# An eight-core attention and int8 gated MLP layer: gate products begin after ten transposed weight units instead of twelve, and one set of products is added on VectorE

## The chip, the cores and the metric

The kernel runs on all 8 cores of one Trainium2 chip. Each core handles one of the 8 batch entries and reads all weights itself. The metric is the device time of the slowest core, in microseconds; less is better.

## The reference

`x` is (8, 256, 1024), the context has the same shape, and there are two gates. Per batch entry, with `t` tokens and `d` features (cut to what matters):

```python
# 1. autocorrelation attention, 8 heads of 128 channels, K = V = ctx
q, k, v = split(layernorm(x)), split(ctx), split(ctx)
corr = ifft(fft(q) * conj(fft(k))).real          # over the 256 positions
w, idx = top_k(corr, 11); w = softmax(w)
out = sum_i w[i] * v[min(idx[i] + pos, 255)]
x = x + tanh(g_xattn) * out
# 2. gated MLP with int8 weights and activations, I = 2752
h = rmsnorm(layernorm(x)) * rmsnorm_weight
q, s = quant(h)                                  # per token, to +-127
Wgq, Wuq = quant_rows(Wg), quant_rows(Wu)        # per row: scale = max|row| / 127
g = silu((q @ Wgq.T) * s * wsg) * ((q @ Wuq.T) * s * wsu)
q2, s2 = quant(g); Wdq = quant_rows(Wd)
x = x + tanh(g_ffn) * (q2 @ Wdq.T) * s2 * wsd
```

## The kernel before

**Engines and queues.** Everything is written by hand: each engine has its own instruction list, in the order of the code, and waits for counters (semaphores) that the others raise. All loads stand in SyncE's list. A load into a room that held something else waits, in that list, until the older contents have been rounded.

**Attention.** It is done in the frequency domain, in two halves of 4 heads (called heads 0 and 1 in the code, `h`), each 128 x 512 words wide per pair of spectra. The last step builds the result of 256 tokens as two products per half, `aggregate(h, t)`, where `t` is the half of the tokens. For `t` = 0 TensorE multiplies four inverse-transform tables with `S1[h]`, the weighted held products that VectorE makes in `weighted(h)`, and then the same four tables with `KS[h]`, the key products that GpSimd makes in `key_products(h)`; all eight matmuls (fp32, 512 columns) add up in one bank. For `t` = 1 it multiplies the tables with `US[h]`, made by GpSimd in `held_products(h)`, and adds one matmul with `S1[h]`. VectorE adds each bank to `x` in `residual(h, t)` and takes its statistics, and after the fourth it computes the norms and the int8 scale of each token (`normalised`, `largest_token`, and a row of tiny operations). ScalarE then rounds the tokens to bytes, TensorE transposes them, ScalarE widens them to bf16 in `qT`.

**Weight units.** The weights come as 30 units. Units 0 to 21 are the gate/up matrices, 128 rows of each in one 1 MB unit (unit 21 is half as large); units 22 to 29 are the down matrix, 1.376 MB each. Each unit passes four engines: VectorE takes the row maxima (L873) and their inverses (L896), GpSimd rounds to int8 (L581; L585 and L587 for the down matrix), TensorE transposes (four int8 packed in a word, L1232), ScalarE widens to bf16 (L684). Every engine has a function `weights(end)` that does its part of all units up to `end`; the numbers that are passed set where in its list the work stands. `READY` is how many units TensorE has transposed when the gate products begin. VectorE is `AHEAD` = 4 units further at that point.

**Gate products.** `gate_up(i)` is 16 bf16 matmuls of 256 columns (L1374) into one of four banks. Two such products form pair `p`, and for each pair VectorE scales the gate half (`gate(p)`, L1091), ScalarE applies silu (L829) and writes the up half out (L833), which frees the bank, and GpSimd multiplies them (L666). After `gate(p)` VectorE takes the maxima up to unit `SCALED[p]`; GpSimd rounds up to `SCALED[p-1]` ahead of its products of pair `p`; TensorE and ScalarE take units up to `TRANSPOSED_BY[p]` within pair `p`. After the last pair (`last_gate`, L1099) the hidden values are quantised and the down products run (L1418).

**Rooms.** `GU_ROOMS` gives each unit its room in SBUF: 0 to 3 are in `raw`, 4 to 7 take space that the attention has left, and are first loaded after an aggregate is finished.

## Time and profile before

| | |
|---|---|
| median of 3 runs | 186.71 us (184.99 to 188.03) |
| the profiled execution | 186.72 us |
| its span on the slowest core (core 4) | 184.2 us, cores 180.4 to 184.2 us |
| busy in the span | TensorE 149.7 us (81%), VectorE 152.1 (83%), ScalarE 111.0 (60%), GpSimd 120.2 (65%) |
| chain that ended last, by engine | TensorE 40%, VectorE 33%, DMA 8%, ScalarE 5%, GpSimd 4% |
| mean granted TensorE clock, 8 cores | 0.906 to 0.929 |

Times in the trace are counted from the first instruction of a core. PE is TensorE, DVE VectorE, ACT ScalarE, POOL GpSimd, SPq SyncE's queue. The chain is followed back from the last instruction, each step to what released it. In a timeline, brackets behind a row give the idle time before it and what ended it.

### The profile page before, as it was taken

How to read it: one execution, taken by the hardware profiler on the slowest of the kernel's cores; microseconds unless marked ns; L12 is line 12 of the kernel's file. 1: busy time of each engine (PE TensorE's matmuls, PEld its weight loads, DVE VectorE, ACT ScalarE, POOL GpSimd, SP SyncE). 2: the span in 40 equal slices, each digit the busy share in tenths (PEclk: the TensorE clock that was granted, in tenths of full speed). 3: DMA queues.
4: the chain of work that ended last, by engine and by line, in shares of the span. 5: the costliest groups of instructions: out<-in, count | busy, mean ns of one | idle time of the engine just before them, and what ended most of it. 6: DMA issues, size and time to landing. Idle time of an engine off the chain costs nothing.

```text
span 184.2 us, 2933 instructions; the slowest of 8 cores (180.4 to 184.2 us)
## 1 busy us (share of the span) xinstructions
PE 149.7 (81%) x1061; PEld 106.5 (58%) x1061; DVE 152.1 (83%) x232; ACT 111.0 (60%) x145; POOL 120.2 (65%) x119
## 2 busy tenths in 40 slices
PE   0374699389797799996069999999999877999993
PEld 0121675147543345442057998999777645789893
DVE  0379989999999985958899779999997899999363
ACT  2054428971429374403189799998579798737560
POOL 1010994649996899990549879999987606068800
PEclk9999789969998789988756999999999999999999
DMA  4999997496954999999976931789998080000131
GB/s 140 262 313 309 341 354 247 123 351 221 297 123 153 333 287 325 308 299 319 327 272 207 301 147 35 277 305 311 304 311 300 10 299 4 0 4 28 32 114 57
DMA packets 8780, 40.28 MB, mean 219 GB/s; under 512 B 1346, under 2 KB 3522, under 8 KB 5056
## 3 DMA queue, kind: packets, MB, share of 16 engines
q1 hardware_dynamic: 8768, 40.11, 67.5%
q8 instruction: 8, 0.13, 0.3%
q14 instruction: 4, 0.03, 0.1%
HBM read 37.49 MB, written 1.05 MB: 209 GB/s over the span
## 4 chain that ended last, share of the span: by engine, by line
PE 40%; DVE 33%; DMA 8%; issue 6%; ACT 5%; POOL 4%; SPq 2%; DVEq 0%; POOLq 0%
DVE am L873 13%; PE work L1418 11%; PE work L1374 7%; DMA raw<-in_wgu 4%; PE work L1317 4%; DMA xl<-in_x 4%; PE work L1281 3%; PE work L1301 3%; PE slots L1232 3%; DVE region L1091 3%; POOL stage L581 2%; PE work L1313 2%; DVE region L1162 2%; PE work L1250 2%; DVE region L1118 2%
## 5 line engine op out<-in xcount | busy, mean ns | idle before, releaser
L684 ACT ACTIVATE wT<-slots 128x2048 bf16<-128x2048 int8 (+1 forms) x22 | 40.0, 1857 | 16.1 <-PE slots L1232 16.1
L873 DVE TENSOR_REDUCE am<-raw 128x2 f32<-128x2050 f32 (+2 forms) x20 | 47.4, 2372 | 1.6 <-DMA raw<-in_wgu 0.8
L581 POOL TENSOR_SCALAR stage<-raw,rw 128x1024 int8<-128x1024 f32 x31 | 34.3, 1120 | 13.9 <-DVE rw L896 13.3
L1374 PE MATMUL work<-region,wT 128*128 128x256 bf16 (+1 forms) x352 | 42.2, 278 | 1.1 <-ACT region L833 1.1
L1374 PEld LDWEIGHTS work<-region,wT 128*128 128x128 bf16 (+1 forms) x352 | 34.9, 100 | 6.7 <-ACT region L833 1.9
L1418 PE MATMUL work<-region 128*128 128x128 bf16 x352 | 24.0, 220 | 1.3 <-ACT region L846 1.3
L1418 PEld LDWEIGHTS work<-region 128*128 128x128 bf16 x352 | 20.6, 98 | 4.7 <-ACT region L846 2.3
L873 DVE TENSOR_REDUCE am<-region 128x2 f32<-128x2050 f32 (+1 forms) x9 | 22.7, 2520 | 0.1
L1250 PE MATMUL work<-region,const 128*128 128x512 f32 x28 | 14.6, 665 | 9.6 <-DMA const<-in_fwd 7.5
L733 ACT ACTIVATE region<-work 128x512 f32<-128x512 f32 x14 | 8.2, 595 | 16.9 <-PE work L1250 12.4
L695 ACT ACTIVATE region<-slots 128x2048 bf16<-128x2048 int8 x8 | 15.0, 1871 | 5.5 <-PE slots L1238 5.5
L585 POOL TENSOR_SCALAR stage<-raw,rw 128x2560 int8<-128x2560 f32 x5 | 12.0, 2398 | 9.0 <-DVE rw L899 9.0
L1232 PE MATMUL slots<-ident,stage 128*128 128x128 f32 x86 | 14.2, 292 | 3.7 <-POOL stage L581 3.7
L666 POOL TENSOR_TENSOR region<-region 128x256 f32<-128x256 f32 x20 | 14.6, 744 | 2.9 <-ACT region L833 2.8
L829 ACT ACTIVATE region<-region,am 128x256 f32<-128x256 f32 (+1 forms) x22 | 11.8, 536 | 6.7 <-DVE region L1091 5.2
L1232 PEld LDWEIGHTS slots<-ident,stage 128*128 128x128 f32 x86 | 10.9, 150 | 8.4 <-issue 3.3
L1250 PEld LDWEIGHTS work<-region,const 128*128 128x128 f32 x28 | 5.6, 214 | 16.2 <-DMA const<-in_fwd 7.5
L581 POOL TENSOR_SCALAR stage<-region,rw 128x1024 int8<-128x1024 f32 x12 | 13.3, 1122 | 0.2 <-DVE rw L896 0.2
L585 POOL TENSOR_SCALAR stage<-region,rw 128x2560 int8<-128x2560 f32 x3 | 7.2, 2397 | 7.3 <-DVE rw L899 7.2
L1301 PE MATMUL work<-region,const 128*128 128x512 f32 x16 | 10.7, 830 | 0.6 <-ACT region L777 0.6
L833 ACT ACTIVATE region<-work,am 128x256 f32<-128x256 f32 x20 | 10.5, 527 | 0.0
L1171 DVE SCALAR_TENSOR_TENSOR region<-work,cols,const 128x128 f32<-128x128 f32 x16 | 5.0, 347 | 5.5 <-ACT const L733 3.6
(126 smaller groups left out, 252.6 us busy)
## 6 DMA issues: line engine op xcount, KB each, us to landing
raw<-in_wgu SPq DMA_DIRECT2D x15, 1024.0 KB, 9.9
raw<-in_wd SPq DMA_DIRECT2D x5, 1376.0 KB, 7.6
region<-in_wgu SPq DMA_DIRECT2D x6, 1024.0 KB, 12.6
region<-in_wd SPq DMA_DIRECT2D x3, 1376.0 KB, 10.0
region<-in_ctx SPq DMA_DIRECT2D x2, 512.0 KB, 7.4
xl<-in_x SPq DMA_DIRECT2D x2, 512.0 KB, 7.7
region<-region SPq DMA_DIRECT2D x4, 256.0 KB, 3.6
out<-xl SPq DMA_DIRECT2D x7, 128.0 KB, 1.8
```

The source lines that it names most:

```text
L581: pool.tensor_scalar(to[:, g * D:(g + 1) * D], raw_gu(u)[:, g, :], rw[:, u, g:g + 1], QMAX, ALU.mult, ALU.mult).then_inc(rounded_by_pool, 1)
L585: pool.tensor_scalar(to[:, 0:WD_PACKED], src[:, 0:WD_PACKED], rw[:, u, 0:1], 1.0, ALU.mult, ALU.mult).then_inc(rounded_by_pool, 1)
L666: pool.tensor_tensor(hidden_tile(i), hidden_tile(i), gs[p % 2][:, i % 2, :], ALU.mult).then_inc(hidden_done, 1)
L684: act.activation(wT[:, u % WT_SLOTS].rearrange("p g (b e) n -> p (g b) e n", e=QUAD)[:, 0:blocks], slot_bytes(at, 0, blocks), ACT.Copy).th ...
L695: act.activation(quads[:, 0:4], slot_bytes(at, 0, 4), ACT.Copy).then_inc(slot_free, 1)
L829: act.activation(t, t, ACT.Silu, scale=am[0:n, i, 0:1]).then_inc(silu_done, 1)
L873: dve.tensor_reduce(am[:, u, 0:n], src, AX_X, ALU.max, apply_absolute_value=True).then_inc(row_max_done, 1)
L1232: mm = pe.transpose(dst[:, b, :], words[:, b * P:(b + 1) * P], ident[:, :])
L1250: filled(pe.matmul(use(name, h, i), table(first, i), src[:, i, :], start=True, stop=True), name, h, i)
L1301: filled(pe.matmul(use("wf", h, i), table(C_FWD, i % 2), WT[:, i // 2, :], start=True, stop=True), "wf", h, i)
L1374: mm = pe.matmul(bank[0:n, g * L:(g + 1) * L], w, qT[:, k, :], start=(k == 0), stop=(k == NK - 1))
L1418: mm = pe.matmul(work[:, b, t * P:(t + 1) * P], q2[0:n, i, t * P:(t + 1) * P], wdT[j % WDT_SLOTS][0:n, i, :], start=(i == 0), stop=(i == N ...
```

## The change

Four things, in one edit.

1. In `aggregate(1, 0)` the four matmuls with `S1[1]` are gone. VectorE adds `S1[1]` to `KS[1]` beforehand, in two operations of 128 x 1024 words, and TensorE multiplies the sum. The first half (`h` = 0) keeps its eight matmuls.
2. In `aggregate(h, 1)` the matmul with `S1[h]` comes first and the four with `US[h]` after it.
3. Units 10 and 11 move from ahead of the token norms to after them on VectorE and GpSimd, and from ahead of the first gate product to behind the first and second on TensorE. Unit 8's rounding moves behind the products of half 1 on GpSimd. In the tables `SCALED` and `TRANSPOSED_BY` everything that follows stands about one unit later.
4. Rooms: units 14, 15, 16 go to 6, 7, 0 instead of 0, 6, 7.

```diff
-GU_ROOMS = [0, 1, 2, 3, 0, 1, 2, 3, 0, 1, 4, 5, 2, 3, 0, 6, 7, 1, 4, 5, 2, 3]
+GU_ROOMS = [0, 1, 2, 3, 0, 1, 2, 3, 0, 1, 4, 5, 2, 3, 6, 7, 0, 1, 4, 5, 2, 3]
-READY = 12
+READY = 10
 AHEAD = 4
-SCALED = [17, 19, 20, 22, 23, 24, 25, 26, 26, 26, 26]
-TRANSPOSED_BY = [14, 16, 17, 19, 20, 21, 22, 23, 23, 23, 24]
+SCALED = [16, 17, 19, 20, 22, 23, 24, 25, 26, 26, 26]
+TRANSPOSED_BY = [12, 14, 16, 17, 19, 20, 22, 23, 23, 23, 24]
@@ GpSimd
-            weights(9)
+            weights(8)
             key_products(1)
             held_products(1)
@@ VectorE
             weights(10)
             weighted(1)
+            for k in range(2):
+                dve.wait_ge(weighted_done, 2 + k + 1)
+                dve.wait_ge(key_prod_done, 2 + k + 1)
+                dve.tensor_tensor(KS[1][:, k], KS[1][:, k], S1[1][:, k], ALU.add).then_inc(joined_done, 1)
             residual(0, 1)
-            weights(READY)
@@ TensorE, aggregate(h, t)
                 if t == 0:
+                    if h == 0:
+                        for j in range(4):
+                            pe.wait_ge(weighted_done, j // 2 + 1)
+                            pe.matmul(bank, table(C_AGG, j), S1[h][:, j // 2, j % 2, :], start=(j == 0), stop=False)
                     for j in range(4):
-                        pe.wait_ge(weighted_done, 2 * h + j // 2 + 1)
-                        pe.matmul(bank, table(C_AGG, j), S1[h][:, j // 2, j % 2, :], start=(j == 0), stop=False)
-                    for j in range(4):
-                        pe.wait_ge(key_prod_done, 2 * h + j // 2 + 1)
-                        mm = pe.matmul(bank, table(C_AGG, j), KS[h][:, j // 2, j % 2, :], start=False, stop=(j == 3))
+                        if h == 0:
+                            pe.wait_ge(key_prod_done, j // 2 + 1)
+                        else:
+                            pe.wait_ge(joined_done, j // 2 + 1)
+                        mm = pe.matmul(bank, table(C_AGG, j), KS[h][:, j // 2, j % 2, :], start=(h == 1 and j == 0), stop=(j == 3))
                 else:
+                    pe.wait_ge(weighted_done, 2 * h + 2)
+                    pe.matmul(bank, const[:, C_SUM:C_SUM + P], S1[h][:, 1, 0, :], start=True, stop=False)
                     for j in range(4):
                         pe.wait_ge(held_prod_done, 2 * h + j // 2 + 1)
-                        pe.matmul(bank, table(C_AGG, j), US[h][:, j // 2, j % 2, :], start=(j == 0), stop=False)
-                    mm = pe.matmul(bank, const[:, C_SUM:C_SUM + P], S1[h][:, 1, 0, :], start=False, stop=True)
+                        mm = pe.matmul(bank, table(C_AGG, j), US[h][:, j // 2, j % 2, :], start=False, stop=(j == 3))
@@ TensorE
             aggregate(0, 1)
-            weights(9)
+            weights(8)
             aggregate(1, 0)
             aggregate(1, 1)
             weights(Q_AFTER)
```

On TensorE, from `aggregate(0, 1)` to the first gate product, it was in the kernel before (L1310 multiplies `S1`, L1313 `KS`, L1317 `US`, L1318 is the single matmul, L1357 the tokens' transposes):

```order
L1317 MATMUL work<-region,const 128x512 x4
L1318 MATMUL work<-region,const 128x512
L1232 MATMUL slots<-ident,stage 128x128 x8
L1310 MATMUL work<-region,const 128x512 x4
L1313 MATMUL work<-region,const 128x512 x4
L1317 MATMUL work<-region,const 128x512 x4
L1318 MATMUL work<-region,const 128x512
L1232 MATMUL slots<-ident,stage 128x128 x4
L1357 MATMUL slots<-ident,region 128x128 x4
L1324 MATMUL work<-ident,cols 128x128 x2
L1232 MATMUL slots<-ident,stage 128x128 x8
L1374 MATMUL work<-region,wT 128x256 x16
```

and is now (L1321 is `KS`, L1324 the single matmul, L1327 `US`, L1366 the tokens):

```order
L1324 MATMUL work<-region,const 128x512
L1327 MATMUL work<-region,const 128x512 x4
L1236 MATMUL slots<-ident,stage 128x128 x4
L1321 MATMUL work<-region,const 128x512 x4
L1324 MATMUL work<-region,const 128x512
L1327 MATMUL work<-region,const 128x512 x4
L1236 MATMUL slots<-ident,stage 128x128 x8
L1366 MATMUL slots<-ident,region 128x128 x4
L1333 MATMUL work<-ident,cols 128x128 x2
L1383 MATMUL work<-region,wT 128x256 x16
```

Four matmuls of 512 columns are gone between the aggregates, one unit's four transposes have moved behind them, and the eight transposes ahead of the first gate product now stand behind the first and the second.

On VectorE, from `weighted(1)` to the first two residuals that follow, it was

```order
L992 TENSOR_TENSOR region<-region,work 128x1024 x2
L1001 SCALAR_TENSOR_TENSOR xl<-work,tanhs,xl 128x512
L1005 BN_STATS bn<-xl 128x6
L873 TENSOR_REDUCE am<-region 128x2
L896 RECIPROCAL rw<-am 128x2
L873 TENSOR_REDUCE am<-region 128x2
L896 RECIPROCAL rw<-am 128x2
L1001 SCALAR_TENSOR_TENSOR xl<-work,tanhs,xl 128x512
```

and is now

```order
L993 TENSOR_TENSOR region<-region,work 128x1024 x2
L1046 TENSOR_TENSOR region<-region 128x1024 x2
L1002 SCALAR_TENSOR_TENSOR xl<-work,tanhs,xl 128x512
L1006 BN_STATS bn<-xl 128x6
L1002 SCALAR_TENSOR_TENSOR xl<-work,tanhs,xl 128x512
```

The two additions (L1046) have come in, and the maxima of units 10 and 11 are gone from here.

On GpSimd, around the key and held products of half 1 (L615 and L622 before, L616 and L623 now), it was

```order
L581 TENSOR_SCALAR stage<-raw,rw 128x1024 x4
L615 TENSOR_TENSOR region<-region 128x1024 x2
L622 TENSOR_TENSOR region<-region 128x1024 x2
L650 MEMSET region 128x2 x2
L581 TENSOR_SCALAR stage<-raw,rw 128x1024 x2
L581 TENSOR_SCALAR stage<-region,rw 128x1024 x4
L654 TENSOR_TENSOR cols<-cols,minus_half 128x2
```

and is now

```order
L582 TENSOR_SCALAR stage<-raw,rw 128x1024 x2
L616 TENSOR_TENSOR region<-region 128x1024 x2
L623 TENSOR_TENSOR region<-region 128x1024 x2
L651 MEMSET region 128x2 x2
L582 TENSOR_SCALAR stage<-raw,rw 128x1024 x4
L655 TENSOR_TENSOR cols<-cols,minus_half 128x2
```

Each unit is two roundings: unit 8 has moved behind the products, and units 10 and 11 (`region`, x4) have moved behind the norms.

## Rows read from the trace of the kernel before

**Rows 1.** The chain that ended last, core 4: start us, us, what

```profile
72.53 3.44 PE work L1310 x8
75.96 4.16 PE work L1313 x8
80.12 4.20 PE work L1317 x8
84.32 1.06 PE work L1318 x2
...
96.94 3.21 PE work L1374 x16
...
100.59 1.75 PE work L1374 x16
102.34 0.44 PE slots L1232 x4
```

**Rows 2.** Timeline of VectorE, core 4, 66 to 92: start us, us

```profile
67.50 2.35 DVE L992 TENSOR_TENSOR region<-region,work 128x1024 f32<-128x1024 f32 x2 [0.53 <-PE work L1301]
71.77 0.75 DVE L1001 SCALAR_TENSOR_TENSOR xl<-work,tanhs,xl 128x512 f32<-128x512 f32 x1 [1.91 <-PE work L1318]
...
87.42 1.27 DVE L1052 SCALAR_TENSOR_TENSOR region<-xl,cols,region 128x1024 f32<-128x1024 f32 x1
...
91.90 2.28 DVE L873 TENSOR_REDUCE am<-raw 128x2 f32<-128x2050 f32 x1
```

**Rows 3.** Timeline of GpSimd, core 4, 60 to 91

```profile
62.37 2.21 POOL L581 TENSOR_SCALAR stage<-raw,rw 128x1024 int8<-128x1024 f32 x2 [0.56 <-PE slots L1232]
...
66.93 4.68 POOL L615 TENSOR_TENSOR region<-region 128x1024 f32<-128x1024 f32 x2
71.55 4.69 POOL L622 TENSOR_TENSOR region<-region 128x1024 f32<-128x1024 f32 x2
...
87.59 1.68 POOL L654 TENSOR_TENSOR cols<-cols,minus_half 128x2 f32<-128x2 f32 x1 [4.71 <-DVE cols L1051]
```

**Rows 4.** Timelines of VectorE and GpSimd, core 2, 80 to 82

```profile
81.10 1.69 DVE L1052 SCALAR_TENSOR_TENSOR region<-xl,cols,region 128x1024 f32<-128x1024 f32 x1
...
81.66 2.12 POOL L581 TENSOR_SCALAR stage<-region,rw 128x1024 int8<-128x1024 f32 x1
```

**Rows 5.** Timeline of ScalarE, core 4

```profile
65.67 0.60 ACT L733 ACTIVATE region<-work 128x512 f32<-128x512 f32 x1 [1.11 <-PE work L1301]
...
103.16 0.51 ACT L829 ACTIVATE region<-region,am 128x256 f32<-128x256 f32 x1 [1.26 <-DVE region L1091]
...
108.21 0.52 ACT L829 ACTIVATE region<-region,am 128x256 f32<-128x256 f32 x1
...
113.25 0.55 ACT L829 ACTIVATE region<-region,am 128x256 f32<-128x256 f32 x1
```

**Rows 6.** Timeline of VectorE, core 4, gates of pairs 0 to 3 and 9, last gates

```profile
102.43 0.69 DVE L1091 TENSOR_TENSOR region<-work,region 128x512 f32<-128x512 f32 x1 [0.88 <-PE work L1374]
...
106.81 0.69 DVE L1091 TENSOR_TENSOR region<-work,region 128x512 f32<-128x512 f32 x1 [1.29 <-PE work L1374]
...
112.23 0.69 DVE L1091 TENSOR_TENSOR region<-work,region 128x512 f32<-128x512 f32 x1
...
115.26 0.69 DVE L1091 TENSOR_TENSOR region<-work,region 128x512 f32<-128x512 f32 x1
...
139.56 0.69 DVE L1091 TENSOR_TENSOR region<-work,region 128x512 f32<-128x512 f32 x1 [0.79 <-PE work L1374]
...
141.81 0.43 DVE L1099 TENSOR_TENSOR region<-work,region 128x256 f32<-128x256 f32 x1
...
143.67 0.42 DVE L1099 TENSOR_TENSOR region<-work,region 64x256 f32<-64x256 f32 x1 [0.38 <-PE work L1374]
```

**Rows 7.** GpSimd, core 4: first gated product of pair 1

```profile
109.20 1.50 POOL L666 TENSOR_TENSOR region<-region 128x256 f32<-128x256 f32 x2 [1.30 <-ACT region L833]
```

**Rows 8.** A stretch of core 4: busy us by engine, then clock, DMA share, GB/s

```profile
96.00:99.00 3.00, 3.00 (x15) 2.04 (x14) 2.93 (x4) 3.00 (x4) 2.83 (x3) 0.50 0.24 57
```

More of the change, by code:

```diff
@@ L347, in program @@
         weighted_done = sem("weighted_done")
+        joined_done = sem("joined_done")
         held_prod_done = sem("held_prod_done")
```

## The prediction

> **What bounds the kernel now.** I read the chain that ended last first, since every engine is busy between 60% and 83% of the span and that settles nothing. At the end of the attention the chain is TensorE's own list: four matmuls with `S1` in 3.44 us, four with `KS` in 4.16, four with `US` in 4.20 and the single one in 1.06, without a gap, ending at 85.38 [rows 1]. From there it goes through VectorE's norms, ScalarE's rounding and the tokens' transposes to the first gate product at 96.94. The next view is VectorE's timeline in the gate stage. Gate 0 starts at 102.43 after 0.88 us of waiting for TensorE, gate 1 at 106.81 after 1.29, and from gate 1 to the last gates, 35.0 us later, the only wait is 0.79 us at gate 9 [rows 6]. So the gate stage goes at VectorE's pace, with the maxima as its load. ScalarE and GpSimd are nearly full too: ScalarE starts pair 1 at 108.21 and pair 2 at 113.25 without idle time between [rows 5]. The change therefore trades two stages: it shortens TensorE's list in the first and puts two units (10 and 11) on VectorE, GpSimd and ScalarE in the second.
>
> **Part 1: the aggregates.** Four matmuls go, 3.44 us. Unit 7's and 8's eight transposes between the aggregates become four; at 0.44 us a unit [rows 1], that is 0.44 us more. TensorE could end at 85.38 - 3.88 = 81.5, and part of the remaining matmuls would come before the point from which four take 4.16 instead of 3.44 (another 0.7 us). All of that needs the sums in time. VectorE ends `weighted(1)` at 67.50 + 2.35 = 69.85 and then sat idle for 1.91 us until 71.77 [rows 2], so there is room for 128 x 1024 additions of some 1.2 us each. But GpSimd must first have made the key products. It can start them earlier than at 66.93: unit 7's rounding ends at 62.37 + 2.21 = 64.58, and the last spectrum they read is written out at 65.67 + 0.60 = 66.27 [rows 3, 5]. Two products in 4.68 end at 70.95, and the held products are queued right behind them.
>
> Here is the cost that I take to be real. An addition reads two operands in SBUF, and so does L1052. In the trace L1052 and GpSimd shut each other out. It takes 1.27 us with GpSimd idle at its start [rows 2]; on core 2 it was issued at 81.10 into a rounding that ended at about 81.7, and took 1.69, ending at 82.79. The next rounding, issued at 81.66, took 2.12 instead of its usual 1.1, ending at 83.78 [rows 4]. On core 4 GpSimd's power at 87.59, issued into L1052's 1.27 us, took 1.68 and ended 0.6 us after L1052 [rows 2, 3]. So VectorE waits for the running GpSimd instruction, goes ahead of the next one, and holds that one up for some 1.1 us.
>
> The Trainium skill says the same of this pair (SBUF — State Buffer, "SBUF: two separate sides"): a VectorE operation with two SBUF inputs and a GpSimd operation take the shared port pair as an exclusive lock, whoever starts first, for the whole instruction. By that rule the addition is the kind of work that should not be put beside GpSimd's products; the trace agrees, with 1.69 and 2.12 us for operations of 1.27 and 1.1.
>
> Worked through: addition 0 is issued at 69.9, waits for the second key product and runs from 70.95 to 72.05. The first held product has by then waited 1.1 us; I take it to go next and to end at 72.05 + 2.24 = 74.3. Addition 1 waits for it and ends at 74.3 + 1.1 = 75.4. TensorE, ready at about 72.1, does its first two matmuls and waits from 73.9 to 75.5. The last two take 2 x 1.04, to 77.6, and the five of `aggregate(1, 1)` 5.26 [rows 1], to 82.85. The second held product, at 75.4 + 2.24 = 77.65, is needed at 80.7. So TensorE ends 2.5 us earlier than at 85.38. No row shows which engine wins when one has waited and the other has its next instruction ready. If VectorE keeps the port, addition 1 ends at 73.2, TensorE never waits and ends at 80.85, 4.5 us earlier. I take 2.5, since the rows show each engine going first after it has waited, and keep both ends.
>
> The single matmul that now comes first costs the same in either place. Unit 8's rounding and unit 9's, behind the held products, end at about 82.3, or 83.4 if L1052 gets in between; the powers are needed at some 85.1. Nothing there is on the path. Rooms: unit 16 is now loaded when unit 8 has been rounded, some 80 instead of 72, and unit 18 at some 92 instead of 81; VectorE needs them after 105. Moving the loads costs nothing as long as this margin of over 10 us stands. Unit 24 has the smallest one: it needs unit 19 rounded, near 121.7, against a need at about 133.4.
>
> **Part 2: the token norms.** They hold no moved work and shift whole. VectorE's four maxima start 2.5 us earlier than at 91.90 [rows 2], with units 10 to 13 in place of 12 to 15, and gate product 0 too, since it waits for `qT`. TensorE no longer has eight transposes to do ahead of it, but they filled the wait for `qT`; behind products 0 and 1 the first costs 0.44 us before gate 0, exactly as unit 12's did. Gate 0 thus comes 2.5 us earlier, at 99.9.
>
> **Part 3: the gate stage, counted from gate 0.** One unit with its gate is 115.26 - 112.23 = 3.03 us, two units with a gate 112.23 - 106.81 = 5.42 [rows 6]; a unit alone is 2.4. Now gate 0 is followed by units 14 and 15: gate 1 at 5.42 instead of 4.38 (before, one unit, and 1.29 of it waiting, which is now filled). Gate 2 stands at 8.45, gate 3 at 13.87, gate 4 at 16.90 if nothing holds it up. ScalarE: pair 1 begins at 5.42 + 0.73 = 6.15 (102.43 to 103.16), pair 2 after 113.25 - 108.21 = 5.04 more, at 11.19 [rows 5]. GpSimd's products of pair 2 begin about 1.0 us after that (109.20 against 108.21) and take 1.50 [rows 5, 7], to 13.7; only then does it round unit 17, 2.2 us, to 15.9. TensorE, with gate product 8 done by then, transposes 17, and does product 9 in 1.75: gate 4 at 17.95, 1.05 us late. From the same sums units 18, 20 and 22 come just in time for the gates 5 to 7.
> From gate 1 to the last gates VectorE had 35.0 us with 0.79 idle, for units 17 to 25. It now has one more: 35.0 - 0.79 + 2.4 + 1.05 = 37.7. With the 5.42 ahead, `last_gate(20)` comes at 43.1 instead of 39.4. From there to the second last gate it was 1.86 with 0.38 of waiting, now 1.48 [rows 6]: 44.6 instead of 41.24. The stage is 3.35 us longer.
> All that follows (hidden maximum, quantising, down products) hangs on that last gate on VectorE and on ScalarE alike and moves with it. Units 22 to 29 keep their order there, and GpSimd's unit 25 ends about 46.8, where TensorE needs it at about 47.2.
>
> **Sum.** -2.5 + 3.35 = +0.85 us on the profiled 186.72, which is the median of the runs (186.71): **187.5**. Nearly all of what the aggregates give, VectorE gives back, as the two units were taken from a place where it waited for TensorE and put into one where TensorE waits for it.
>
> **Rivals.** *The additions are not split by the held product* (VectorE keeps the port, or the products come so early that it makes no difference): -4.5 + 3.35 gives 185.6. For it: VectorE's next instruction is ready at once; against it: on core 2 the operation that had waited went next. *The gate stage takes the two units for nothing*, because the 0.88 us at gate 0 goes too and GpSimd is never late: stage +1.4, with -4.5 to -2.5 upstream, 183.6 to 185.6. Against it: it needs ScalarE's pair 2 a full microsecond earlier than its own rows allow. *The gates start cold*, which would make it slower. TensorE's clock was granted at 0.50, its lower level of 1.2 GHz, from 96 to 99 [rows 8], and gate product 0 took 3.21 us instead of 1.75 [rows 1]. Before, eight transposes kept the engine busy ahead of it; now it has nothing to do until `qT` is there. If the full clock comes back only after product 1, that one and a unit's transposes cost 1.5 + 0.4 more, and gate 0 with everything after it is 1.9 us later: 189.4. It decides if product 1 on the slowest core still runs at over 3 us. Should GpSimd also be late once more, at gate 6 as at gate 4, another 1.05 gives 190.5. *The change doesn't do what it says* would be units 10 and 11 ending up as what product 10 waits for; they are transposed behind products 0 and 1, so it gets no chance of its own.
>
> **How the numbers follow.** Chances: forecast 0.48; no split 0.24; two units for nothing 0.09; cold start 0.19, a third of it with the second GpSimd wait. A measurement of this kernel tells about 2% (3.7 us) from no change, so the bounds are 183.0 and 190.4. Only the cold start with the second GpSimd wait (a third of 0.19) lies above, and only part of the two units for nothing below, with the scatter of the runs: faster 0.06, same 0.87, slower 0.07. Runs of one kernel differ by some 1 us to either side, and the range takes in the first rival and most of the cold start: 184.5 to 189.4.
>
> **What would show it.** Addition 1 ending near 75.4 and over 1.2 us long, with TensorE idle 1.6 us before the second pair of `KS` matmuls (right), or ending by 73.3 (first rival). `aggregate(1, 1)` ending at about 82.9. Gate 0 about 2.5 us earlier than 102.43; gate 4 waiting about 1 us for TensorE, and TensorE there for a rounding; `last_gate(20)` 43 us after gate 0. I am wrong if VectorE shows idle time in the gate stage that these sums don't have, or if a maximum waits for a DMA.

## The result, and the profile after

The changed kernel took 188.49 us, the median of four runs (188.21 to 189.74), against 186.05 for the kernel before on the same chip: a ratio of 1.013 [1.008, 1.017]. That is 1.3% slower, within the 2% that counts as no change, and on the slower side of it; 187.5 had been forecast, in a range of 184.5 to 189.4. The profiled execution took 188.21 with a span of 185.8 on core 2 (before 186.72 and 184.2). In some executions of every kernel the cores of a die show a lower mean granted clock (0.80 to 0.89) and take some per cent longer; such executions, and such cores of a profiled one, are left out of the ratios and readings here.

From the page of the changed kernel: busy time, share and instructions of each engine.

```profile
PE 148.6 (80%) x1053; PEld 105.6 (57%) x1053; DVE 156.9 (84%) x234; ACT 111.3 (60%) x145; POOL 122.2 (66%) x119
```

Beside the slowest core before, the other engines' work hardly moved, and VectorE's busy time grew to 156.9 us from 152.1. The two additions alone are recorded at 6.47 us, and about 4.1 of it is time in which an addition was recorded as running but stood still (the pair takes 2.36 alone, as experiment 3 will show). VectorE, core 2, from `weighted(1)` to the second residual, as start and duration in us:

```profile
66.74 2.35 DVE L993 TENSOR_TENSOR region<-region,work 128x1024 f32<-128x1024 f32 x2
69.41 6.47 DVE L1046 TENSOR_TENSOR region<-region 128x1024 f32<-128x1024 f32 x2 [0.31 <-POOL region L616]
75.81 0.74 DVE L1002 SCALAR_TENSOR_TENSOR xl<-work,tanhs,xl 128x512 f32<-128x512 f32 x1
```

GpSimd on the same core, key products (L616) and held products (L623):

```profile
64.53 4.68 POOL L616 TENSOR_TENSOR region<-region 128x1024 f32<-128x1024 f32 x2
69.17 5.63 POOL L623 TENSOR_TENSOR region<-region 128x1024 f32<-128x1024 f32 x2
```

And TensorE, the `KS` matmuls, which need the sums:

```profile
72.75 5.18 PE L1321 MATMUL work<-region,const 128*128 128x512 f32 x8 [2.56 <-DVE region L1046]
77.76 1.02 PE L1324 MATMUL work<-region,const 128*128 128x512 f32 x2
78.62 3.60 PE L1327 MATMUL work<-region,const 128*128 128x512 f32 x8
```

Two additions took 6.47 us, a pair of held products 5.63 instead of 4.69 [rows 3], and TensorE waited 2.56. The wait had a second price: from 73 to 75 us the granted clock was 0.50, and the four `KS` matmuls (eight records) took 5.18 us without a gap. Four such matmuls take 3.60 at the full clock.

```profile
73.00:75.00 2.00, 2.00 (x3) 0.89 (x4) 2.00 (x1) 0.00 (x0) 2.00 (x4) 0.50 0.99 295
```

(The columns are busy us of TensorE, its weight load, VectorE, ScalarE and GpSimd, then the granted clock, the DMA share and GB/s.) On core 0 the order is plainer, since the two instructions are shown apart there: VectorE's two additions, then GpSimd's last key and first held product.

```profile
68.96 2.01 DVE L1046 TENSOR_TENSOR region<-region 128x1024 f32<-128x1024 f32 x1 [0.31 <-DVE region L993]
70.89 3.37 DVE L1046 TENSOR_TENSOR region<-region 128x1024 f32<-128x1024 f32 x1
```

```profile
67.53 2.36 POOL L616 TENSOR_TENSOR region<-region 128x1024 f32<-128x1024 f32 x1
69.85 3.34 POOL L623 TENSOR_TENSOR region<-region 128x1024 f32<-128x1024 f32 x1
```

Addition 0 begins at 68.96, stands until the key product ends at 69.89, and ends at 70.97. The held product issued at 69.85 is recorded at 3.34 us and ends at 73.2: it stood still for addition 0 and then ran. Addition 1, ready at 70.89, stood for it and ended at 74.26. The two engines take turns, on all eight cores. On cores 1 and 2 both additions met a held product; on the other six only the second did, and TensorE waited 1.13 to 1.25 us ahead of the second `KS` pair and then ran at its full clock (1.98 us for the four records of that pair).

All the same the aggregates ended earlier, at 82.22 on core 2. The place where it is lost again is the gates' start. TensorE, core 2, the first of the tokens' transposes, then gate product 0 (16 matmuls), unit 10's transposes, product 1, and product 2:

```profile
90.12 0.66 PE L1366 MATMUL slots<-ident,region 128*128 128x128 f32 x2 [7.03 <-ACT region L813]
...
93.88 3.57 PE L1383 MATMUL work<-region,wT 128*128 128x256 bf16 x16 [1.69 <-ACT region L818]
97.24 1.06 PE L1236 MATMUL slots<-ident,stage 128*128 128x128 f32 x4
98.09 2.65 PE L1383 MATMUL work<-region,wT 128*128 128x256 bf16 x16
...
101.02 1.91 PE L1383 MATMUL work<-region,wT 128*128 128x256 bf16 x16
```

The same core in stretches:

```profile
86.00:90.00 4.00, 0.00 (x0) 0.00 (x0) 3.54 (x12) 1.51 (x3) 1.18 (x3) 0.50 0.53 215
90.00:94.00 4.00, 1.90 (x7) 1.14 (x8) 3.93 (x5) 3.22 (x4) 2.34 (x3) 0.50 0.00 0
94.00:98.00 4.00, 4.00 (x20) 3.10 (x19) 3.97 (x3) 1.29 (x2) 3.83 (x4) 0.50 0.81 262
98.00:101.00 3.00, 3.00 (x22) 2.42 (x21) 0.61 (x3) 0.00 (x0) 2.70 (x3) 0.73 0.97 298
```

The clock was down at 0.50 before the gates: TensorE had been idle for 7.03 us during the norms. It then did a few transposes and was idle for another 1.69 us ahead of product 0, where eight transposes stood before. Product 0 runs wholly at a granted clock of 0.50 (1.2 GHz) in 3.57 us, the transposes behind it take 1.06 instead of 0.60, product 1 2.65 instead of 1.91. In the kernel before, the same core had product 0 half as cold, and gate 0 without a wait:

```profile
95.82 2.34 PE L1374 MATMUL work<-region,wT 128*128 128x256 bf16 x16
```

```profile
100.44 0.69 DVE L1091 TENSOR_TENSOR region<-work,region 128x512 f32<-128x512 f32 x1
```

What VectorE makes of the change, core 2: gate 0, gate 4, and the last two gates.

```profile
100.84 0.69 DVE L1095 TENSOR_TENSOR region<-work,region 128x512 f32<-128x512 f32 x1 [2.36 <-PE work L1383]
...
119.02 0.69 DVE L1095 TENSOR_TENSOR region<-work,region 128x512 f32<-128x512 f32 x1 [0.94 <-PE work L1383]
...
143.92 0.41 DVE L1103 TENSOR_TENSOR region<-work,region 128x256 f32<-128x256 f32 x1
...
145.32 0.40 DVE L1103 TENSOR_TENSOR region<-work,region 64x256 f32<-64x256 f32 x1
```

One core can mislead, since the cores come out of the attention up to 3 us apart. The mean of all eight, worked out from the same rows on each core (us from the core's start; the first maximum after the norms marks their end):

| | before | after | difference |
|---|---|---|---|
| `weighted(1)` starts | 66.57 | 66.80 | +0.23 |
| aggregates end | 83.96 | 81.19 | -2.77 |
| norms end | 90.48 | 87.94 | -2.54 |
| gate product 0 takes | 2.49 | 3.54 | +1.05 |
| VectorE's wait at gate 0 | 0.28 | 2.15 | +1.87 |
| gate 0 starts | 100.39 | 99.72 | -0.67 |
| gate 0 to `last_gate(20)` | 39.36 | 43.10 | +3.74 |
| `last_gate(20)` to `last_gate(21)` | 1.86 | 1.39 | -0.47 |
| from there to the end | 40.47 | 40.47 | 0 |
| span | 182.09 | 184.69 | +2.60 |

So -2.54 up to the end of the norms, +1.87 at the gates' start, +3.27 in the gate stage: +2.60 us.

Not all of the -2.77 is the change's doing. In the profiled execution of the kernel before, TensorE's clock was granted at 0.81 from 78 to 84 us on all eight cores, and on each of them the eight `US` records (the four matmuls with `US[1]`) took 4.38 us. In experiment 11 the same instructions of the same kernel ran on another chip at a clock of 1.00, and took 3.60 on all eight cores. Core 4 before, then core 0 in experiment 11:

```profile
78.00:82.00 4.00, 4.00 (x9) 1.63 (x8) 1.69 (x4) 0.00 (x0) 4.00 (x5) 0.81 1.02 311
```

```profile
78.00:82.00 4.00, 4.00 (x10) 1.71 (x9) 2.82 (x5) 0.00 (x0) 4.00 (x4) 1.00 1.04 330
```

Counted from the start of `weighted(1)`, so that a core's late arrival falls out, the aggregates end after 17.40 us in the mean before, after 16.15 in experiment 11, and after 14.39 in the changed kernel, where the `US` records took 3.60 on all cores. Of the 3.0 us between the first and the last, some 1.8 go with the change and some 1.2 with the lower clock in the first of these traces. What lowered it there is not known.

### The profile page after: what moved, and what is told of

Read it like the earlier page. It is cut to its first block, busy times and chain, and to the rows that moved or that the text cites. A ratio compares the mean times of both kernels' runs of the same rounds, so it can differ in the third digit from the quotient of the medians.

```text
span 185.8 us, 2921 instructions; the slowest of 8 cores (183.6 to 185.8 us)
## 1 busy us (share of the span) xinstructions
PE 148.6 (80%) x1053; PEld 105.6 (57%) x1053; DVE 156.9 (84%) x234; ACT 111.3 (60%) x145; POOL 122.2 (66%) x119
## 3 DMA queue, kind: packets, MB, share of 16 engines
HBM read 37.49 MB, written 1.05 MB: 207 GB/s over the span
## 4 chain that ended last, share of the span: by engine, by line
DVE 40%; PE 32%; issue 9%; ACT 6%; POOL 6%; DMA 4%; SPq 0%; DVEq 0%; POOLq 0%; ACTq 0%
DVE am L874 12%; PE work L1427 11%; PE work L1383 5%; PE work L1285 5%; DMA xl<-in_x 4%; PE work L1305 4%; POOL stage L582 3%; PE work L1321 3%; DVE region L1095 2%; DVE region L1166 2%; DVE region L1046 2%; DVE region L969 2%; ACT wT L685 2%; DVE M L964 2%; PE slots L1236 1%
## 5 line engine op out<-in xcount | busy, mean ns | idle before, releaser
L1383 PE MATMUL work<-region,wT 128*128 128x256 bf16 (+1 forms) x352 | 43.4, 282 | 1.8 <-ACT region L818 1.7
L582 POOL TENSOR_SCALAR stage<-raw,rw 128x1024 int8<-128x1024 f32 x31 | 35.2, 1150 | 9.6 <-DVE rw L897 9.0
L1383 PEld LDWEIGHTS work<-region,wT 128*128 128x128 bf16 (+1 forms) x352 | 35.6, 102 | 7.4 <-issue 2.3
L1254 PE MATMUL work<-region,const 128*128 128x512 f32 x28 | 15.9, 718 | 9.7 <-DMA const<-in_fwd 6.6
L1321 PE MATMUL work<-region,const 128*128 128x512 f32 x16 | 9.6, 753 | 2.6 <-DVE region L1046 2.6
L1305 PE MATMUL work<-region,const 128*128 128x512 f32 x16 | 10.4, 810 | 0.6 <-ACT region L778 0.6
```

What stands on the lines that cost most here:

```text
L582: pool.tensor_scalar(to[:, g * D:(g + 1) * D], raw_gu(u)[:, g, :], rw[:, u, g:g + 1], QMAX, ALU.mult, ALU.mult).then_inc(rounded_by_pool, 1)
L1254: filled(pe.matmul(use(name, h, i), table(first, i), src[:, i, :], start=True, stop=True), name, h, i)
L1305: filled(pe.matmul(use("wf", h, i), table(C_FWD, i % 2), WT[:, i // 2, :], start=True, stop=True), "wf", h, i)
L1321: mm = pe.matmul(bank, table(C_AGG, j), KS[h][:, j // 2, j % 2, :], start=(h == 1 and j == 0), stop=(j == 3))
L1383: mm = pe.matmul(bank[0:n, g * L:(g + 1) * L], w, qT[:, k, :], start=(k == 0), stop=(k == NK - 1))
```

## The experiments

Four chips were used (1 to 4 on one, 5 to 8 on a second, 9 to 11 on a third, 12 on a fourth); each ratio is to the kernel before on the same chip. "Mean" is the mean over eight cores of one profiled execution, made as in the table.

**1. Ten units without the additions.** The changed kernel with this taken back: the four `S1` matmuls of head 1 again, no additions.

```diff
-            for k in range(2):
-                ...
-                dve.tensor_tensor(KS[1][:, k], KS[1][:, k], S1[1][:, k], ALU.add).then_inc(joined_done, 1)
@@ aggregate(h, t)
+                        pe.matmul(bank, table(C_AGG, j), S1[h][:, j // 2, j % 2, :], start=(j == 0), stop=False)
```

> The changed kernel without the two additions: aggregate(1, 0) has its eight matmuls again, everything else (ten transposed units, tables, rooms, unit 8's place) stays. My theory (the additions give 2.5 to 2.8 us at the end of the aggregates, the moved units cost 3.4 us in the gate stage, and the cold gate product 1.9): the aggregates end 0.4 us ahead of the kernel before, gate 0 comes 1.5 us later than there, last_gate(20) 43.1 us after gate 0; in all +4.9 us, near 191. Rival (the additions are what costs, the moved units are free): near 186.

Measured 191.3 us, a ratio of 1.030 [1.020, 1.041]. In the mean the aggregates end at 82.70, gate 0 waits 1.75, product 0 takes 3.55, the stage is 43.11. The ratio rests on two executions, and its time on one late core: core 5 of the profiled one starts `weighted(1)` at 69.75, against 67.23 in the mean. The mean span is 185.75 us, 3.7 more than before's 182.09, where +4.9 was expected. So the moved units alone make the kernel slower, by 2 to 3%. The additions, however badly they run, give something: the aggregates end 1.5 us earlier with them, 1.1 us (15.47 to 14.39) if both are counted from `weighted(1)`.

**2. The additions without the moved units.** The kernel before with the additions and the new order of the aggregates; still twelve units.

```diff
@@ VectorE, before's table of units (READY = 12)
             weighted(1)
+            for k in range(2):
+                ...
+                dve.tensor_tensor(KS[1][:, k], KS[1][:, k], S1[1][:, k], ALU.add).then_inc(joined_done, 1)
             residual(0, 1)
             weights(READY)
```

> The kernel before with the two additions and the matmul order of the aggregates alone: twelve units first, old tables and rooms, unit 8 rounded ahead of the products, units 10 and 11 behind residual(0, 1) on VectorE. My theory: gate stage 39.4 us as before; the additions are split by GpSimd's held products and end some 5 us after they are issued, then VectorE still has the maxima of units 10 and 11 (4.9 us) ahead of residual(1, 0), so the norms come about 2 us later than before although TensorE ends its aggregates over 1 us earlier: near 188. Rival (the four matmuls saved are a plain gain that only the moved units ate): 183 to 184.

Only one run counts, 189.05 us against a median of 185.42, and in the profile only cores 2 and 3, so this is no more than one look. On them the aggregates end at 81.57 and 81.98, but the norms end 11.2 us later instead of 6.5. VectorE on core 3 shows why: the additions, the first residual, units 10's and 11's maxima, and only then the second.

```profile
69.36 6.29 DVE L1046 TENSOR_TENSOR region<-region 128x1024 f32<-128x1024 f32 x2 [0.31 <-DVE region L993]
75.57 0.74 DVE L1002 SCALAR_TENSOR_TENSOR xl<-work,tanhs,xl 128x512 f32<-128x512 f32 x1
...
77.07 2.27 DVE L874 TENSOR_REDUCE am<-region 128x2 f32<-128x2050 f32 x1
...
79.45 2.27 DVE L874 TENSOR_REDUCE am<-region 128x2 f32<-128x2050 f32 x1
...
81.86 0.75 DVE L1002 SCALAR_TENSOR_TENSOR xl<-work,tanhs,xl 128x512 f32<-128x512 f32 x1
```

The two halves belong together: with the additions in, there is no room for two units' maxima ahead of the norms.

**3. The held products behind the additions.** The changed kernel with one wait more on GpSimd, so that it has nothing to take turns with.

```diff
             key_products(1)
+            pool.wait_ge(joined_done, 2)
             held_products(1)
```

> The changed kernel, where GpSimd starts the held products of half 1 only after both additions. The port theory: each addition takes 1.2 to 1.3 us, the second ends some 2.5 us after the second key product, TensorE no longer waits between its KS matmuls, the aggregates end 2 to 4 us earlier (most on the cores where both additions met a held product), the time falls by about 2.5 us to near 186. Rival (something else stretches the additions, such as their own operands or the size): they stay over 2 us, and holding GpSimd back makes the aggregates later, 189 or more.

VectorE and GpSimd on core 0:

```profile
69.05 2.36 DVE L1047 TENSOR_TENSOR region<-region 128x1024 f32<-128x1024 f32 x2 [0.31 <-POOL region L616]
...
80.56 2.15 DVE L1057 SCALAR_TENSOR_TENSOR region<-xl,cols,region 128x1024 f32<-128x1024 f32 x1
```

```profile
71.49 4.66 POOL L623 TENSOR_TENSOR region<-region 128x1024 f32<-128x1024 f32 x2 [2.61 <-DVE region L1047]
```

The pair of additions takes 2.36 us on three cores and 2.71 to 3.15 on the others, where the first still meets a running key product, instead of 4.63 to 6.50; and the held products are back at 4.66. The turns are what stretched both. In the mean the aggregates end at 79.45, 1.73 us earlier than in the changed kernel, but the norms only 0.95. Gate 0 starts at 98.11, 1.61 earlier, since its wait is shorter too (1.49 instead of 2.15). From the aggregates' end the norms now take 7.5 us instead of 6.8: VectorE's own list has become the late one, and the square of the second token half, at 80.56, now meets a rounding of GpSimd and takes 2.15 us instead of 1.27. The ratio is 1.007 [1.001, 1.012]: 0.6% less than the changed kernel's 1.013 (measured on another chip), half of what was expected.

**4. TensorE kept busy.** The changed kernel with matmuls that nobody reads, in the two waits ahead of gate product 0.

```diff
+            def idle_work(n):
+                for _ in range(n):
+                    pe.matmul(use("gu", 3)[:, 0:L], wT[:, 0, 0, 0, :], wT[:, 0, 0, 0:2, :], start=True, stop=True)
+            idle_work(50)   (behind weights(Q_AFTER), ahead of the tokens' transposes)
+            idle_work(12)   (behind the broadcast of the norms, ahead of gate product 0)
```

> The changed kernel with 50 matmuls of 256 columns, whose results nobody reads, after units 8 and 9 are transposed, and 12 more between the tokens' transposes and gate product 0. The clock theory: the clock is granted in full at gate product 0, which then takes 1.9 us instead of 3.5, gate 0 no longer waits for TensorE (2.2 us of waiting go), the gate stage stays at 43.1 us, and the time falls by about 2 us to near 186.5. Rival (gate 0 is late for another reason, such as units 10 and 11 standing behind the products): 0 to -0.5.

TensorE on core 6: the 12 unread matmuls, product 0, a unit's transposes, product 1.

```profile
91.83 1.47 PE L1364 MATMUL work<-wT 128*128 128x256 bf16 x12
93.90 1.91 PE L1391 MATMUL work<-region,wT 128*128 128x256 bf16 x16 [0.59 <-ACT region L818]
```

```profile
94.00:98.00 4.00, 4.00 (x38) 3.65 (x37) 3.97 (x3) 1.31 (x2) 3.68 (x4) 1.00 0.50 152
```

With 50 matmuls in the idle time of the norms and 12 behind it, the granted clock is 1.00 where it had been 0.50, product 0 takes 1.91 on every core, and gate 0 waits nowhere; in the mean it starts at 97.63 instead of 99.72. Stage and tail are as in the changed kernel (43.10 and 40.67). The ratio is 1.006 [1.001, 1.011]. The cold clock is the whole of gate 0's wait: 2.1 us.

**5. Both repairs,** the wait of 3 and the matmuls of 4. This run and the next three fell on a chip on which even the kernel before took 198.17 us, so no ratio is read from them, and only single cores of their profiles.

```diff
             key_products(1)
+            pool.wait_ge(joined_done, 2)
             held_products(1)
@@ TensorE, as in 4
+            idle_work(50)
+            idle_work(12)
```

> The changed kernel with both repairs: held products of half 1 behind the additions, and the 50 and 12 matmuls whose results nobody reads. If the split additions and the cold gate product are two independent costs, their savings add: gate 0 never waits, the aggregates end near 79.4 in the mean of the cores, the gate stage stays at 43.1 us, and the ratio to the kernel before is near 0.99. Rival (one lateness hides the other): the same as the busy TensorE alone, 1.005.

On cores 0 and 1 the spans were 182.2 and 183.0, the stage 43.11 and 43.12, and gate 0 waited 0.45 and 0.32: 50 matmuls outlast the earlier norms, and product 0 came late by them. Two of its eight runs, with a mean granted clock of 0.92 or more on every core, took 185.78 and 186.15 us; the kernel before has no such run on this chip to set beside them.

**6. The kernel before with 50 unread matmuls.**

```diff
@@ TensorE, behind weights(Q_AFTER)
+            idle_work(50)
```

> The kernel before with 50 matmuls whose results nobody reads, after unit 9 is transposed and ahead of the tokens' transposes. The clock theory: gate product 0 takes 1.9 us on every core, gate 0 waits for nothing (0.3 us in the mean), gate 1's wait of 1.3 us goes too, since TensorE's list is what it waits for; -1 to -1.5 us, ratio 0.993. Rival (the cold clock costs only when TensorE has nothing ahead of product 0, as in the changed kernel): 1.000.

197.2 us against 198.17, with no core in its profile that can be read; it is inconclusive, and was made again as 11.

**7. The same, with unit 12's maxima and rounding ahead of the norms,** and **8, that with its table entry one unit on.** The question was whether the gate stage gets shorter if a unit leaves it.

```diff
@@ 7, VectorE and GpSimd, ahead of the norms
-            weights(READY)
+            weights(READY + 1)
@@ 8
-SCALED = [17, 19, 20, 22, 23, 24, 25, 26, 26, 26, 26]
+SCALED = [18, 19, 20, 22, 23, 24, 25, 26, 26, 26, 26]
```

> The kernel before, busy TensorE as in the run before this one, and unit 12's maxima and rounding also ahead of the norms on VectorE and GpSimd, TensorE's transposes unmoved: the opposite of what the change does. If VectorE's idle time ahead of residual(1, 0) (2.1 us) is free room and the gate stage goes at VectorE's pace, the norms come 0.3 us later at most, gate 0 is no longer bound by VectorE, and the time falls by 1 to 2 us against the run before this one: ratio 0.985. Rival (the stage is bound by the coupling of ScalarE, GpSimd and TensorE, not by VectorE's load): the same as the run before this one.

> As the run before this one, with SCALED[0] at 18 instead of 17, so that VectorE takes the maxima of units 16 and 17 behind gate 0 and only 18 behind gate 1. If gate 1 waits for TensorE over 1 us in the run before this one, this fills that wait: another -1 us. If it does not wait there: no difference.

7 took 196.83 us and 8 took 196.72, beside 197.2 for 6. In the profile of 7 no core can be read, in that of 8 cores 0 to 3. On these gate 0 waited 1.95 to 3.27 us for TensorE, the norms came 7.9 to 8.3 us after the aggregates instead of 6.5, and the stage was 39.22 instead of 39.36. One unit less behind the norms gives nothing there: the freed maximum is turned into a wait, since TensorE's products then set the first gates. It suggests that the kernel before had the two engines about level at the stage's start; no run tests that alone.

**9. The changed kernel again,** on a third chip.

> The changed kernel as it is, once more, beside the two that follow. If the first measurement stands: ratio 1.008 to 1.017. Rival (part of the 1.3% was the chip or the moment): under 1.005. On every core that runs undisturbed: gate 0 waiting 1 to 2.4 us, gate stage 43.1 us.

188.78, 190.04 and 191.53 us, ratio 1.023 [1.015, 1.032]. On the six cores that are read gate 0 waited 1.16 to 2.33 and the stage was 43.1. The slowdown is there again, if anything larger.

**10. Both repairs again.**

```diff
@@ against 5
-            idle_work(50)
+            idle_work(40)
```

> The changed kernel with both repairs, held products behind the additions and a busy TensorE (40 unread matmuls instead of 50, so that they end before the tokens are ready). Two independent costs: 4 us under the changed kernel, ratio to the kernel before near 0.99; gate 0 waits under 0.3 us, gate stage 43.1. Rival (one lateness hides the other): no better than either repair alone, 1.005.

Five runs of 185.55 to 187.84, ratio 1.005 [0.999, 1.011]. In the mean the aggregates end at 80.27, product 0 takes 1.91, gate 0 stands at 97.36 without a wait, the span is 182.44: 2.25 less than the changed kernel's, and the same as before (182.09 in the first profile, 182.03 over its five runs on this chip). The two repairs give back what was lost, but no more. The expected 0.99 is a miss: the 3 us between gate 0 before (100.39) and here are eaten by the stage, 43.11 instead of 39.36.

**11. The kernel before with 45 unread matmuls** on the same chip.

```diff
@@ against 6
-            idle_work(50)
+            idle_work(45)
```

> The kernel before with 45 unread matmuls ahead of the tokens' transposes. Clock theory: gate product 0 takes 1.9 us on every undisturbed core, gate 0 does not wait, gate 1's 1.3 us of waiting shrink; ratio 0.993. Rival (the cold clock costs nothing here): 1.000.

184.9 us, ratio 0.996 [0.993, 1.000], the lowest ratio that is read here, and hardly clear of no change. Product 0 still took 1.91 to 3.01, so the 45 did not keep the clock up on every core; on core 0 an idle time of 2.70 us followed them, and product 0 took 2.30. Gate 1's wait hardly shrank, against what was expected: 1.05 us in the mean instead of 1.18. VectorE, core 0, gates 0 and 1:

```profile
99.49 0.69 DVE L1091 TENSOR_TENSOR region<-work,region 128x512 f32<-128x512 f32 x1
...
103.79 0.69 DVE L1091 TENSOR_TENSOR region<-work,region 128x512 f32<-128x512 f32 x1 [1.21 <-PE work L1382]
```

On the cores where product 0 took 1.91 us gate 1 still waited 0.66 and 0.91, as it did 0.91 before on the two cores with such a product. So the greater part of that wait is TensorE's own list at its full clock, and at most 0.4 us of the 1.29 is a cold one.

**12. Unit 17's rounding one gate earlier,** on top of 10.

```diff
-SCALED = [16, 17, 19, 20, 22, 23, 24, 25, 26, 26, 26]
+SCALED = [16, 18, 19, 20, 22, 23, 24, 25, 26, 26, 26]
```

> The kernel with both repairs (held products behind the additions, 40 and 12 unread matmuls), and SCALED[1] at 18 instead of 17: the maxima of unit 17 come behind gate 1 instead of gate 2, and GpSimd rounds it ahead of its products of pair 2. The stage's extra length over the kernel before (43.1 against 39.35 us from gate 0 to the last gates) is by my sum 2.4 us of one more unit on VectorE, 0.5 us of waits that both have, and 0.9 us in which gate 4 waits for unit 17's rounding. Then that last piece goes: stage near 42.2 us, gate 4 without a wait, the time 0.9 us lower. Rival (the stage is 43.1 us for VectorE's load alone, the wait is only where its slack shows): 43.1 us again, the wait in another place.

Only cores 0 and 1 are read. On them the stage is 42.28 and 42.25 instead of 43.11, gate 4 does not wait, and the next gate waits 0.45 on core 0:

```profile
112.67 0.69 DVE L1096 TENSOR_TENSOR region<-work,region 128x512 f32<-128x512 f32 x1
...
117.52 0.69 DVE L1096 TENSOR_TENSOR region<-work,region 128x512 f32<-128x512 f32 x1 [0.45 <-PE work L1392]
```

So 0.85 us of the longer stage is the wait for that rounding. The other 2.9 goes with the load: counted from gate 0 the stage has two more units, 4.8 us of maxima, and some 1.6 of it falls into time that VectorE spent waiting before (1.29 and 0.79 us [rows 6] against 0.45 now), which leaves 3.2. Whether 10 with this entry beats the kernel before stays open.

## Why the prediction was right, and where not

*The additions* (part 1) took turns as forecast. Counted from the start of `weighted(1)`, addition 1 was to end after 7.9 us (75.4 less 67.50); on core 0, where one was split, it ended after 7.96, and on core 2, where both were, after 9.14. TensorE was to be idle for 1.6 us and was for 1.1 to 2.6. This was the point at which I said that no row shows who wins when one engine has waited and the other has its next instruction ready: in every row here it is the one that waited. The size at the end is in part luck. The aggregates were to end 2.5 us earlier and ended 2.77 earlier, but the sum kept the slow matmuls of [rows 1] (4.20 and 1.06) for `aggregate(1, 1)`, which now took 3.60 and 1.02, and it was set against an end that the clock of 0.81 had made some 1.2 us late. Experiment 3 shows that the turns are what stretched the additions. Its aggregates end at 79.45, 4.51 us ahead of before's 83.96, where the first rival said 4.5; that agreement has the same 1.2 us in it. What I had not seen is that even then the time would not follow, as VectorE's residuals and squares are the next thing late. By the rule of the Trainium skill (SBUF — State Buffer, "SBUF: two separate sides") a VectorE operation with two SBUF inputs and a GpSimd operation that reads SBUF shut each other out for a whole instruction. The trace agrees: 6.47 us for what takes 2.36 alone.

*The norms* shifted nearly whole, 2.54 us; they took 6.75 us instead of 6.52.

*Gate 0 "2.5 us earlier"* is the step that failed: it came 0.67 earlier in the mean and 0.4 later on core 2 (100.44 to 100.84). The transposes behind product 0 were to cost "0.44 us before gate 0, exactly as unit 12's did"; they cost 0.85, between two products that ran cold. My "cold start" rival had the mechanism, and 1.9 us as its price, where the wait at gate 0 grew by 1.87. The agreement is in part luck: the price was for a cold product 1 and cold transposes on top of a product 0 of 3.21 us, and what came is +1.05 on product 0, +0.4 on the transposes (core 2) and +0.6 on product 1. I gave it 0.19 and made it an alternative to the forecast, when it is independent of it: both happened. The evidence was in hand. Product 0 took 3.21 us in the very profile I worked from [rows 1], with eight transposes ahead of it [rows 8]; take these away and the least to expect is the same again on all cores. I had read core 4 as a typical core, and it was the coldest: the mean before was 2.49 us, and two cores had 1.91. Its point of decision was put wrongly as well: product 1 "at over 3 us" wasn't reached (2.47 to 2.68 on seven cores, 1.91 on core 1), since the full clock came back within it or before it. Experiment 4 shows the cause, not only the coincidence: with TensorE busy, the wait is 0.00 on eight cores.

*The gate stage* was to be 43.1 us from gate 0 to `last_gate(20)` instead of 39.4, and was 43.10 instead of 39.36, the same on every core to 0.03. (The sum for gate 4 has a small slip: 15.9, a unit's transposes of 0.44 and a product of 1.75 make 18.1 and not 17.95.) It was built from rows 6 alone, by counting units per gate. Gate 4's wait for unit 17's rounding was to be 1.05 and was 0.94, by 12 worth 0.85. A wait of 0.26 at gate 2 had not been seen. From `last_gate(20)` to `last_gate(21)` it was to be 1.48 and was 1.39. The tail was to be unchanged and was. No maximum waited for a DMA.

*The sum.* Forecast -2.5 + 3.35 = +0.85; measured -2.54 + 1.87 + 3.27 = +2.60 in the mean span, +2.4 us in the medians. The third term held for its reason, the first in part by luck, and the middle one was missing: the direction (slower, by little) was foreseen, the size was a third of what came. The 187.5 itself lies only 1.0 us below the measured 188.49, since it was counted from a median of 186.71 that a fourth run brought to 186.05. The range holds 188.49 because it was drawn to take in most of a cold start that the forecast leaves out.

*The rivals.* "No split" did not occur, nor "two units for nothing": the stage took 3.3 us for them. The second GpSimd wait, which would have gone with the cold start, did not occur either: gate 6 waits for nothing.

What stays open: why 1.7 us less on the aggregates (3) gave some 0.6% of time, a little less than the per-core means say (1.5 us of 185); the spread between runs of that kernel, 186.5 to 188.6, is wider than the difference. Nor is it shown why 9 stands 1% worse against its own chip than the first measurement did, with the same stage and waits. Part of it may lie in the kernel before, which had its clock of 0.81 in the aggregates in the first comparison's profile and not in that of 11, on the chip of 9.

## What to carry to other kernels

Before work is moved away from in front of a stage, ask two things of the trace: which engine sets the pace where it goes (here two units went from a place where VectorE waited to one where it sets the pace, for 3.3 us), and whether the moved work was what brought TensorE's clock up ahead of the first product (1.9 us). When two mechanisms are independent, such as a cold start and a longer stage, they belong in one sum with a probability on each term, and not in a list of alternatives. And read a cost such as a clock's on all cores, since a profile's slowest core is slow partly for just such a reason. Before a saving is read off two traces, compare the granted clock of the same instructions in both: 1.2 of the 3.0 us here was the clock.

## What the runs showed of the hardware

- VectorE additions with both operands in SBUF and GpSimd's products took strict turns: the engine that had waited went next, even if the other's next instruction was ready at once. It held on all eight cores of the changed kernel. Both sides' recorded durations contain the standing still: on core 0, 3.37 us for an addition of 1.2, and 3.34 for a product of 2.3. One wait on GpSimd took it off (experiment 3).
- After 7.03 us without work in the norms (core 2) TensorE's granted clock stood at 0.50. With only a few transposes behind that and 1.7 us idle, it stayed there for most or all of product 0: 3.34 to 3.57 us on all eight cores, against 1.91 with unread matmuls in both waits. Eight transposes in the second wait, as before, gave anything from 1.91 to 3.23.
- With 50 unread matmuls of 128x256 in the wait of the norms, 12 more ahead of product 0, and a gap of 0.59 us behind these, the clock stayed at 1.00. No run had the 12 alone.
- A wait of 2.56 us in the aggregates was followed by a granted clock of 0.50 (core 2, 73 to 75 us), and the four `KS` matmuls took 5.18 us; on core 1 it was 2.55 us and 5.56. Waits of 1.13 to 1.25 us on six other cores had no such price.
- The same fp32 matmuls of the same kernel took 4.38 us at a granted clock of 0.81 in one execution and 3.60 at 1.00 in another, on all eight cores each time.
